# Preparing the expert stage inside attention, and finishing the last two attention batches on chip

**Trace summary.** How to read it: one execution, slowest core, us unless ns; L and a number is a source line. 1 busy time by engine, 2 the same in 40 slices (tenths; PEclk the granted TensorE clock), 3 DMA queues, 4 the chain that set the end, 5 groups by cost and what they waited for, 6 DMA issues and landing times.

```text
span 414.3 us, 6630 instructions
## 1 busy us (share of the span) xinstructions
PE 374.5 (90%) x2426; PEld 260.8 (63%) x2426; DVE 281.7 (68%) x437; ACT 172.2 (42%) x307; POOL 130.8 (32%) x152
## 2 busy tenths in 40 slices
PE   6999999678588999999997976689999999999994
PEld 4644446343136666666653555578888888888884
DVE  4899998988858699999967252565444444444445
ACT  3400006560333688888861341144423432442321
POOL 1574995441230011333446023322400410330100
PEclk9699999969986799999997789899999999999999
DMA  7726233720432011111113001301210320120003
GB/s 272 235 46 177 50 89 97 259 90 0 155 135 106 2 41 34 50 55 55 55 56 119 0 6 50 103 0 44 92 46 0 89 89 0 44 89 0 0 2 101
DMA packets 22457, 30.36 MB, mean 73 GB/s; under 512 B 5016, under 2 KB 15520, under 8 KB 22304
## 3 DMA queue, kind: packets, MB, share of 16 engines
q1 hardware_dynamic: 21424, 29.48, 22.4%
q10 hardware_dynamic: 1008, 0.54, 0.5%
HBM read 20.31 MB, written 3.41 MB: 57 GB/s over the span
## 4 chain that ended last, share of the span: by engine, by line
PE 74%; DVE 12%; DMA 6%; POOL 3%; issue 2%; ACT 1%; SPq 1%; DVEq 0%; POOLq 0%
PE PS L1211 7%; PE PS L1298 7%; PE PS L1299 7%; PE PS L1300 7%; PE PS L1196 6%; PE PS L1107 4%; PE PS L1314 4%; PE PS L1315 4%; PE PS L1157 4%; PE PS L1316 4%; PE PS L1056 3%; PE PS L1057 3%; PE PS L1060 3%; DVE negm L873 2%; DVE bst L666 2%
## 5 line engine op out<-in xcount | busy, mean ns | idle before, releaser
L873 DVE TENSOR_REDUCE negm<-PS 128x4 f32<-128x1024 f32 x64 | 75.4, 1215 | 11.4 <-PE PS L1157 11.4
L631 POOL TENSOR_TENSOR KS<-C,QS 128x768 fp32r<-128x768 f32 x17 | 31.4, 1847 | 114.5 <-ACT QS L469 114.5
L482 ACT ACTIVATE QS<-osb 128x512 fp32r<-128x512 f32 x34 | 21.5, 632 | 92.5 <-DVE osb L966 92.5
L963 DVE TENSOR_TENSOR KVP<-KVP,PS 128x512 f32<-128x512 f32 x34 | 23.3, 685 | 45.4 <-PE PS L1300 45.4
L1298 PE MATMUL PS<-HI,QS 128*128 128x512 f32 x136 | 54.2, 398 | 0.0
L1299 PE MATMUL PS<-LO,QS 128*128 128x512 f32 x136 | 53.9, 396 | 0.0
L1300 PE MATMUL PS<-HI,KS 128*128 128x512 f32 x136 | 53.5, 394 | 0.0
L432 ACT ACTIVATE KVP<-PS 128x512 f32<-128x512 f32 x64 | 34.3, 599 | 23.0 <-PE PS L1196 22.5
L1314 PE MATMUL PS<-QS 128*128 128x256 f32 x136 | 39.1, 287 | 3.1 <-DVE KS L973 3.1
L1107 PE MATMUL PS<-kq,identb 128*128 128x512 bf16 x124 | 35.0, 434 | 6.2 <-DVE small L690 3.8
L1196 PE MATMUL PS<-Q,KS 32*128 32x256 f32 x256 | 39.5, 343 | 0.0
(11 more groups left out here) (193 smaller groups left out, 691.9 us busy)
## 6 DMA issues: line engine op xcount, KB each, us to landing
C<-wpack_in SPq DMA_DIRECT2D x17, 448.0 KB, 3.3
KS<-KVP SPq DMA_DIRECT2D x12, 256.0 KB, 2.8
T<-kpad_in SPq DMA_DIRECT2D x16, 128.0 KB, 3.1
QS<-HI SPq DMA_DIRECT2D x8, 256.0 KB, 2.7
od_dram<-T SPq DMA_DIRECT2D x16, 128.0 KB
X<-x_in SPq DMA_DIRECT2D x2, 512.0 KB, 5.4
VA<-ctxT_in SPq DMA_DIRECT2D x1, 1024.0 KB, 8.5
C<-ctx_in SPq DMA_DIRECT2D x1, 1024.0 KB, 6.6
```

What stands on the lines that cost most here:

```text
L631: pool.tensor_tensor(WLO[r], WST[r % 2][:, 0:768], WHI[r][:, 0:768].bitcast(f32), ALU.subtract).then_inc(S["wlo_done"], 1)
L873: dve.tensor_reduce(negm[:, o % 2, p // 2, g:g + 2, :], banks(g, 2).rearrange("p (g h s) -> p g h s", g=2, h=2), AX.X, ALU.max, negate=Tru ...
```

**Old kernel.**

| what | before |
|---|---|
| measured time, median of 3 | 424.73 us (416.99 to 425.21) |
| the profiled execution's own time | 416.39 us |
| its span | 414.3 us, mean granted clock 0.941 |
| busy: TensorE, VectorE, ScalarE, GpSimd | 374.5, 281.7, 172.2, 130.8 us |
| VectorE busy in 180 to 200 us (attention) | 18.52 of 20 us |
| TensorE busy in 240 to 260 us (first expert units) | 14.02 of 20 us, clock 0.91 |
| chain of work that ended last | PE 74%, DVE 12%, DMA 6%, POOL 3% |

**Reference program.**

```python
# second layer, per batch: 16 heads of 8, softmax over 256 sources, then the residual
amap = softmax(mask * dot - (1 - mask) * NEG) * mask
x = x + tanh(g_xattn[1]) * einsum('bhts,bhds->bhdt', amap, v)
# experts on the normalised x: 8 experts of width 176, the best two weighted, one shared of 704
h0 = layernorm(x)
logits = h0 @ gate_w.T;  combine = normalised top-2 of softmax(logits)
moe = sum_e combine_e * ((silu(h0 @ w_gate_e) * (h0 @ w_up_e)) @ w_down_e)
shared = ((silu(h0 @ sw_gate) * (h0 @ sw_up)) @ sw_down) * sigmoid(h0 @ shared_gate_w)
x = x + tanh(g_ffn[1]) * (moe + shared)
```

**Modification.** Statistics of batches 0 to 3 are spread over octets 6 to 12, their variance stands in octet 12, and GpSimd instead of VectorE normalises them in octet 12. GpSimd also casts the first three weight chunks. Their transposes stand in octet 14 and the router's product in octet 15, and there are no warming matmuls there. Batches 6 and 7 (BD = 6 and on) don't go through DRAM: ScalarE copies PSUM with a mask that keeps the sums' rows in one half and the values' rows in the other, VectorE swaps the 16-row halves of each 32 rows with a shuffle and merges what PSUM holds with the swapped copy. The second group is normalised and transposed as batches 4 to 6 and then 7.

```diff
+BD = 6
+        side = sb("side", [128, 2])
+        SWAP = [16 + c for c in range(16)] + list(range(16))
...
             regroup(0)
-            for b in range(1, B - 1):
+            for b in range(1, BD):
                 regroup(b)
                 give_back(b - 1)
-            for c in range(2, 4):
-                load_w(c, c % 2)
-            give_back(B - 2)
-            regroup(B - 1)
-            give_back(B - 1)
+                if b > BD - 3:
+                    load_w(b - BD + 4, b % 2)
+            give_back(BD - 1)
...
+            def take_parts(b):
+                act.wait_ge(S["pv_done"], 4 * b + 4)
+                need(act, "od_out", 32 * BD)
+                need(act, "swap_done", b - BD)
+                for e in range(2):
+                    act.activation(OV[0][:, e * L:(e + 1) * L], PS[:, 6, e * L:(e + 1) * L], ACT.Copy, scale=side[:, 1 - e:2 - e]).then_inc(S["parts_done"], 1)
...
             for o in range(NO):
-                for i in range(4):
+                for i in range(3):
                     exp_head(o, i)
+                if o == NO - 2:
+                    take_parts(B - 2)
+                exp_head(o, 3)
...
+            router_exp(0)
+            take_parts(B - 1)
...
-                    act.wait_ge(S["whi_done"], 2)
+                    act.wait_ge(S["whi_done"], 3)
...
-                pool.wait_ge(vn_in[r], 16 * (b // 2) + 16)
-                pool.wait_ge(rd_in[r], 16 * (b // 2) + 16)
+                if b < BD:
+                    pool.wait_ge(vn_in[r], 16 * (b // 2) + 16)
+                    pool.wait_ge(rd_in[r], 16 * (b // 2) + 16)
+                else:
+                    pool.wait_ge(S["ov_done"], b + 1)
+                    pool.wait_ge(S["ready"], b - BD + 1)
...
+            def split_ahead(c):
+                pool.wait_ge(S["e_ps"], 32 * (c + 1))
+                pool.wait_ge(w_in[c % 2], 16 * (c // 2) + 16)
+                pool.tensor_copy(WHI[c], WST[c % 2]).then_inc(S["whi_done"], 1)
+                split_low(c, c)
...
+            for o in range(NO - 2):
+                negate_max(o + 2)
+                if o % 2 == 0 and o > 0:
+                    spread_v(o // 2 + 1)
+                if o % 2 == 1 and o > 4:
+                    add_attention((o - 5) // 2)
+                if o == 6:
+                    split_ahead(0)
+                if o == 8:
+                    clear(CBT[0], ZR)
+                if o == 10:
+                    split_ahead(1)
+                    clear(CBT[1])
+                if o == 12:
+                    power(7, slice(0, 4))
+                    normalise(7, range(4))
+                if o == 13:
+                    split_ahead(2)
             add_attention(B - 3)
+            add_attention(B - 2)
+            power(8, slice(4, 7))
+            pool.wait_ge(S["pv_done"], 2 * NO - 2)
+            normalise(8, range(4, 7))
             split_low(3, 3)
             add_attention(B - 1)
+            power(9, slice(7, 8))
+            normalise(9, range(7, 8))
...
+            def finish(b):
+                sums, inv = VD[b % 2][:, 0:L], OV[1][:, 0:L]
+                dve.wait_ge(S["parts_done"], 2 * (b - BD) + 2)
+                need(dve, "x3_done", 3 * (b - 1) + 1)
+                after(dve, dve.stream_shuffle(OV[1], OV[0], SWAP), "swap_done", b - BD + 1)
+                dve.scalar_tensor_tensor(out=inv, in0=PS[:, 6, L:2 * L], scalar=side[:, 1:2], in1=inv, op0=ALU.mult, op1=ALU.add).then_inc(S["sums_done"], 1)
+                dve.scalar_tensor_tensor(out=sums, in0=PS[:, 6, 0:L], scalar=side[:, 0:1], in1=OV[1][:, L:2 * L],
+                                         op0=ALU.mult, op1=ALU.add).then_inc(S["ov_done"], 1)
+                dve.wait_ge(S["sums_done"], b - BD + 1)
+                dve.reciprocal(VD[b % 2][:, L:2 * L], inv).then_inc(S["ready"], 1)
...
-            normalise(7, early_b)
+            reciprocal_of(BD - 1)
+            finish(B - 2)
+            sums_of(4)
             for j in range(4):
                 dve.wait_ge(q_in[j], 48)
-            take_x(0)
+            take_x(1, slice(0, 4), banks(2, 2))
...
             route(0)
+            sums_of(5)
+            sums_of(6)
+            variance(range(4, 7))
             expert_weights(0)
+            finish(B - 1)
+            dve.wait_ge(S["cbt_zero"], 3)
             split_weights(0)
-            dve.wait_ge(S["x3_done"], 3 * (B - 2) + 1)
-            statistics(late_b[:2])
-            reciprocal_of(B - 2)
-            take_ov(B - 1)
+            sums_of(7)
+            variance(range(7, 8))
             gate_hidden(0, 0)
-            reciprocal_of(B - 1)
+            take_x(2, slice(4, 7), banks(2, 2)[:, 0:768])
             gate_hidden(0, 1)
+            take_x(3, slice(7, 8), PS[:, 3, 256:512])
             gate_hidden(0, 2)
...
-            pe.wait_ge(S["s_used"], 4 * NO)
-            turn_x(0)
+            octet(NO - 2, (lambda: None, lambda: None, lambda: turn_early(0), lambda: turn_early(1)))
             pe.wait_ge(S["router_in"], 32)
-            octet(NO - 1, lambda: logits(0))
+            octet(NO - 1, (lambda: None, lambda: None, lambda: logits(0)))
```

More of the change, by code:

```diff
@@ L159, in flamingo_program @@
             s_ps s_used nm_done aux_ps q2_done e_ps p_done pv_done ov_done od_out rc_done rd_out
+            side_done parts_done swap_done sums_done ready
             x3_done xt_ps xt_done xth_done xtl_done l_ps l_done l_exp cb_done
@@ L438, in take_q2 @@
                 act.activation(Q2[:, o % 2, :, :].rearrange("p a l -> p (a l)"), PS[:, turn_bank(use_of_max(o)), :], ACT.Copy).then_inc(S["q2_done"], 1)
+            def take_parts(b):
[4 more added lines that the diff above has]
+                    act.activation(OV[0][:, e * L:(e + 1) * L], PS[:, 6, e * L:(e + 1) * L], ACT.Copy, scale=side[:, 1 - e:2 - e]).then_inc(S["parts_done"], 1)
+            act.wait_ge(S["side_done"], 2)
             take_q2(0)
             for o in range(NO):
-                for i in range(4):
+                for i in range(3):
                     exp_head(o, i)
+                if o == NO - 2:
+                    take_parts(B - 2)
+                exp_head(o, 3)
                 exp_head(o, 4)
@@ L449, in _ @@
                 exp_head(o, 7)
[L450 to L453, removed]
             def router_exp(t):
@@ L459, in router_exp, with turned_high @@
                 act.activation(CB[:, b, NE:NE + 1], LG[:, b, NE:NE + 1], ACT.Exp, scale=-1.0).then_inc(S["l_exp"], 1)
+            router_exp(0)
+            take_parts(B - 1)
+            def turned_high(n, b):
+                act.wait_ge(S["xt_done"], n)
+                act.activation(XTH[:, :, b, :], XT[:, :, b, :], ACT.Copy).then_inc(S["xth_done"], 1)
             def split_w(i, r):
@@ L485, in act_chunks @@
                 for m in range(8):
-                    if m < 2:
+                    if first and m == 0:
+                        split_w(0, 3)
+                    elif m < 2 and not first:
                         split_w(i, m + 2)
@@ L489, in act_chunks @@
                         split_w(i + 1, m - 6)
-                    if first and m == 4:
+                    if first and m == 3:
                         router_exp(1)
@@ L493, in act_chunks @@
                     act_hi(i, m)
[L494 to L497, removed]
+                    if first and m == 0:
+                        turned_high(2, slice(4, 7))
+                    if first and m == 1:
+                        turned_high(3, slice(7, 8))
             act_chunks(0, first=True)
@@ L621, in _ @@
             pool.wait_ge(S["x3_done"], 1)
[L622 to L627, removed]
             def split_low(c, r):
@@ new lines, in clear, with normalise @@
+            def clear(*tiles):
+                for t in tiles:
+                    pool.memset(t.bitcast(f32), 0.0).then_inc(S["cbt_zero"], 1)
+            def normalise(k, bs):
+                pool.wait_ge(S["rstd_done"], k)
+                for b in bs:
+                    pool.tensor_scalar(XN[:, b, :], X[:, b, :], mv[:, b, 0:1], rstd[:, b:b + 1], ALU.subtract, ALU.mult).then_inc(S["xn_done"], 1)
+            for o in range(NO - 2):
[16 more added lines that the diff above has]
+                    split_ahead(2)
@@ L643, in _ @@
             add_attention(B - 3)
-            split_low(2, 2)
+            add_attention(B - 2)
+            power(8, slice(4, 7))
+            pool.wait_ge(S["pv_done"], 2 * NO - 2)
+            normalise(8, range(4, 7))
             split_low(3, 3)
-            add_attention(B - 2)
             add_attention(B - 1)
[L648 to L652, removed]
+            power(9, slice(7, 8))
@@ L653, in _ @@
+            normalise(9, range(7, 8))
+            for n, b in enumerate((slice(4, 7), slice(7, 8))):
+                pool.wait_ge(S["xth_done"], n + 2)
+                pool.tensor_tensor(XTL[:, :, b, :], XT[:, :, b, :], XTH[:, :, b, :].bitcast(f32), ALU.subtract).then_inc(S["xtl_done"], 1)
             with pool.Fori(1, NCH // 4) as i:
```

(81 more changed lines are left out.)

**Predicted.** TensorE was taken to bound attention and the expert loop, with a seam of dependent work between; 12.7 + 2 + 7 - 1 - 3 = 17.7 us off 424.7 gave 407, taken as 405 us, range 396 to 414.

**Outcome.** New time over old: 0.9752, so faster.

| what | before | after |
|---|---|---|
| median of 10 | 419.88 us (414.33 to 425.21) | 407.02 us (405.18 to 411.51) |
| ratio | 1 | 0.9752, 95% interval 0.9699 to 0.9804 |
| span of the profiled execution | 414.3 us, mean granted clock 0.941 | 408.2 us, mean granted clock 0.919 |

The account below looks back on a forecast made before the run.

Parts of the forecast that it names:

- The first term: Seam between attention and experts: warming matmuls and waits of 3.1 + 3.0 + 6.6 = 12.7 us go, plus about 2 us.
- low clock: Seam stretch at a granted clock of 0.74: about 2 us go along with the matmuls and waits.
- the waits for the normalised rows: Last octet but one: TensorE's waits of 1.62 and 1.42 us, counted as 3.0 us, go with earlier normalising and transposes.
- The warming matmuls: Last two octets of attention: matmuls nobody uses, 3.1 and 6.6 us, all to go.
- The second term: Expert start: finishing batches 6 and 7 on chip brings back 7 of about 10 us of waits through DRAM.
- The costs: VectorE's statistics in attention, 1 us; batch 7's finish and GpSimd's queue before the first gate product, some 3 us.
- The other side: GpSimd's casts and normalisations delay negated maxima, batch 7's chain stalls TensorE, clock falls: 427 us; chance of slower 0.04.

**Why the direction was right and the gain came out smaller.**

Forecast were 405 us with 396 to 414, and 407.02 us was measured. The match in the absolute time is partly luck: a gain of 17.7 us was worked out by terms and 19.7 us was forecast from a median of 424.73 us of three. With ten, the kernel before takes 419.88 us, and the gain is 12.9 us by the medians and 10.4 us by the ratio. The start was taken 4.9 us too high and the gain 7 to 9 us too large, and the two errors mostly cancel.

**The main cause.** Most of the gain comes from preparing the first group of batches inside attention, with the warming matmuls taken out. With this half of the change alone, all batches still sorted through DRAM, the ratio to the kernel before was 0.9781 (9.1 us, interval 2 to 16), and the first gate product came 10.0 us earlier, counted from the last copy of PSUM bank 6 in octet 12. Finishing batches 6 and 7 on chip alone, in the kernel before, gave 0.9914 (3.6 us). Both together gave 0.9752 (10.4 us), so what the finish adds to the preparation is not settled. It shortens the first five units by 7 to 9 us (37.3 us before, 30.4 with it alone, 28.1 and 29.2 in two traces of the changed kernel), but it delays the first of them. Added alone to the kernel before, it brought the first gate product 4.5 us later. Taking it out of the changed kernel, together with the new order of work for the second group, brought that product 6.2 us earlier than in the first trace and 8.8 us earlier than in the second. Of the 8.8 us, 3.8 us belong to the statistics of batch 7 ahead of the first unit, as a run that only moved them behind it showed against that second trace.

**The first term failed: the seam,** the stretch from the last copy of bank 6 in octet 12 to the first gate product. It was said that 12.7 us of warming matmuls and waits, and 2 us of low clock, would go, and with 4 us of new cost 10.7 us would be left at the first gate product. Of two traces of the changed kernel, 3.8 us were left in the first and 1.2 us in the second. The step that failed is that the waits for the normalised rows would go and no other would take their place in octet 14. With all batches sorted through DRAM, where the 3 us for batch 7 don't apply, 13.7 us were to be expected and 10.0 us came. What took the place of the old waits in the changed kernel is a chain that the sum left out: VectorE's on-chip finish of batch 6 writes into the tile that batch 4 uses, so it waits for GpSimd's addition of batch 4, which waits for a transfer from DRAM; bank 6 is only then free, and TensorE waits 2.25 us (3.78 us in the second trace) in octet 14. With a tile of its own for batch 6 the wait was gone, and the first gate product came 2.8 to 5.4 us and the sixth 2.7 to 6.3 us earlier in the one trace of that kernel. Its four executions (399.11 to 414.62 us) are spread too far to show a gain in the whole time.

**The warming matmuls were not all cost.** The prediction took their 3.1 and 6.6 us as lying on the path. Taken out of the kernel before alone, they shortened the stretch from octet 12 to the sixth gate product by 3.4 us only in one trace of each (by the ratio, 0.9852, it is 6.2 us, with an interval from nothing to 12.5): the waits around the transposes grew from 3.0 to 5.2 us, and the granted clock in the 10 us that follow them fell from 0.66 to 0.50 (half speed is the level of 1.2 GHz). The low clock did not go either: the second, third and fourth 10 us after the last copy of bank 6 in octet 12 were granted 0.84, 0.67 and 0.87 in the changed kernel and 1.00, 0.66 and 0.83 before. The Trainium skill, "TensorE: Matmul & The Clock Gate", under "What's actually happening", says that "the default state is throttled, and activity releases the throttle"; the traces agree only in part. They agree at the seam, with 0.50 in the 10 us after its waits and 1.00 once the expert units follow each other. They don't at the start of attention: in the changed kernel's first trace TensorE was busy for 20.00 of the 20 us from 140 to 160, as the profile counts it, at a granted clock of 0.55, where the second trace of the same kernel was busy as long at 0.99.

**The second term was right and somewhat small for the units.** 7 us were forecast from the units for batches 6 and 7 leaving DRAM; 9.1 us came (8.1 us in the second trace). As said above, most of that is given back at the seam. The waits of 7.2 us for `dc` and of 8.3 us for `rd_dram` that the trace before shows in the first units are gone, and they return (7.15 us for `dc`) when all batches go through DRAM.

**The costs.** One microsecond was set against VectorE's new statistics in attention; the two octets up to the last copy of bank 6 in octet 12 took 10.86 us after and 10.87 before, so nothing of it shows there. Three microseconds were set for the finish of batch 7 and GpSimd's queue ahead of the first gate product. That was the right place and size, though not at TensorE's wait, which fell from 2.69 to 1.08 us: VectorE waited 3.36 us for batch 7's addition, and with the statistics of batch 7 put behind the first unit the gate product came 3.8 us sooner. That kernel took 402.74 us, a ratio of 0.9619 (0.9431 to 0.9807), which overlaps with the 0.9752 of the changed one.

**The other side.** GpSimd's new casts and normalisations were named as the way to a slower kernel. Its four normalisations took 4.84 us in octet 12, and the negated maxima followed at 218.83 us; TensorE's wait for them was 0 in the first trace and 0.43 us in the second.

What stays open is the share of the clock in each of these stretches. Between two traces of one kernel the stretch from octet 12 to the sixth gate product differs by 3.6 us, and no run held the clock fixed. Nor was the preparation inside attention run with the warming matmuls kept, so the 9.9 us that both together bring up to the sixth gate product are not divided between them.

**What to carry to other kernels.**

When a path through DRAM is replaced by work on chip, look at which tile the new work writes and who has to be done with it: here the on-chip copy inherited, through a shared tile, a transfer of the very path that it was to avoid, that of batch 4 instead of batch 6. A step that reads a PSUM bank must be priced by when it frees the bank, not only by when its result is needed. Matmuls that only keep TensorE busy can be worth less than their duration when they are removed and the waits that they cover stay: here 3.4 of 9.7 us in one pair of traces.

**What the runs showed of the hardware.**

- A reciprocal costs much more per column than a copy. VectorE took 1.74 us for 128x256 and 0.34 us for 128x32, (1.74 - 0.34) / 224 = 6.2 ns for each further column; copies from PSUM took 0.68 us for 512 columns and 1.20 us for 1024, 1.0 ns each. The path through DRAM had hidden this by spreading the sums over all rows as 128x32. The Trainium skill, "VectorE: DVE Perf Modes", under "First, the fixed hardware budget", says that the reciprocal is an iterative divide with a repeat count of 8; the 6.2 to 1.0 measured here is of that order. No run shows the inside of the divide.
- GpSimd took 1.22 us for each normalisation of 128x256 that VectorE does in 0.41 us, while a product or sum of two tensors of that shape took it 0.73 us.
- TensorE's granted clock stayed low through work in which the profile shows no gap. From 140 to 160 us, at the start of attention, the changed kernel's first trace has TensorE busy for 20.00 of 20 us at 0.55 with 164 matmuls; its second trace has the same 20.00 us at 0.99 with 250.
- One kernel's seam was granted 0.84 and 0.67 in its second and third 10 us (counted from the last copy of bank 6 in octet 12) in one execution and 0.92 and 0.50 in another, without any difference in the program; with 3.6 us between them this is larger than several of the effects that were looked for.
